# Blocks of nodes in a turned ring order, and the last projection and norm inside the mean stage, one block a lap

**Profile.** How to read it: one execution, slowest core, us unless ns; L and a number is a source line. 1 busy time by engine, 2 the same in 40 slices (tenths; PEclk the granted TensorE clock), 3 DMA queues, 4 the chain that set the end, 5 groups by cost and what they waited for, 6 DMA issues and landing times. The chain is left out here.

```text
span 2880.5 us, 54312 instructions
## 1 busy us (share of the span) xinstructions
PE 2160.0 (75%) x10277; PEld 1523.8 (53%) x10278; DVE 1792.5 (62%) x3819; ACT 1364.1 (47%) x3451; POOL 1596.4 (55%) x1694
## 2 busy tenths in 40 slices
PE   8947888888888888888799995555556555656566
PEld 5524555555555555555688884333444443444344
DVE  5647877877878787786699996333333333333356
ACT  2224666666666666665455453333434334434333
POOL 0027667666767667664011114777777777777710
PEclk9959999999999999999899997777777778777877
DMA  4327777777777777774211102333333333333333
GB/s 151 136 92 227 218 218 219 221 216 218 219 220 220 217 222 215 218 218 131 65 35 35 36 31 62 106 105 105 105 105 105 105 105 105 105 105 105 104 90 113
DMA packets 168714, 405.26 MB, mean 141 GB/s; under 512 B 43815, under 2 KB 72064, under 8 KB 168674
## 3 DMA queue, kind: packets, MB, share of 16 engines
q0 software_dynamic: 106496, 328.31, 39.3%
q1 hardware_dynamic: 62178, 76.49, 8.5%
HBM read 376.82 MB, written 27.83 MB: 140 GB/s over the span
## 5 line engine op out<-in xcount | busy, mean ns | idle before, releaser
L949 POOL DMA_INDIRECT kv<-kv_rows,stage x832 | 788.8, 948 | 370.4 <-issue 248.6
L1487 PE MATMUL ps_mean<-r_buf,hot 128*128 x1664 | 577.6, 509 | 426.6 <-SPq L1392 395.6
L1420 POOL DMA_INDIRECT r_buf<-x_rows,r_stage x784 | 743.0, 948 | 245.3 <-issue 222.2
L1465 DVE TENSOR_TENSOR nodes<-nodes,ps_mean 128x256 f32 x832 | 350.5, 421 | 628.2 <-PE ps_mean L1487 573.9
L1487 PEld LDWEIGHTS ps_mean<-r_buf,hot 128*128 128x128 f32 x1664 | 401.0, 252 | 602.8 <-issue 532.6
L1443 ACT ACTIVATE hot<-iota_f,neg_loc 128x128 f32<-128x128 f32 x832 | 265.6, 389 | 586.7 <-PE ps_mean L1487 581.0
L1278 PE MATMUL ps_sum<-kv,hot_m 128*128 128x265 f32 x1664 | 510.3, 400 | 0.0
L1002 ACT ACTIVATE nodes<-ps_sum x832 | 328.3, 395 | 326.6 <-PE ps_sum L1278 238.9
L1259 PE MATMUL ps_q<-nodes,hot_t 128*128 x2496 | 375.9, 282 | 65.7 <-DVE kv L1067 32.2
L1067 DVE TENSOR_TENSOR kv<-kv,ps_q 128x512 f32<-128x512 f32 x416 | 273.1, 678 | 149.5 <-DMA kv<-kv_rows,stage 135.0
L1259 PEld LDWEIGHTS ps_q<-nodes,hot_t 128*128 128x128 bf16 x2496 | 240.5, 96 | 216.4 <-issue 128.2
(11 more groups left out here) (203 smaller groups left out, 2328.5 us busy)
## 6 DMA issues: line engine op xcount, KB each, us to landing
loc_all<-loc_rows SPq DMA_DIRECT2D x52, 512.0 KB
kv<-kv_rows,stage POOLq DMA_INDIRECT x832, 3.7
kv_rows<-kv_sb SPq DMA_DIRECT2D x10, 1280.0 KB, 5.7
r_buf<-x_rows,r_stage POOLq DMA_INDIRECT x784, 2.8
cut_in<-cut_rows SPq DMA_DIRECT2D x416, 8.1 KB
xt<-in_xT SPq DMA_DIRECT2D x10, 640.0 KB, 6.8
x_all<-in_x SPq DMA_DIRECT2D x24, 256.0 KB, 2.7
x_rows<-x_all POOLq DMA_DIRECT2D x24, 256.0 KB, 2.5
```

The source lines that it names most:

```text
L949: pool.indirect_dma_start(out=kv[:, par, g, j, 0:2 * F], out_offset=None, in_=e.kv_rows[:, :], in_offset=bass.IndirectOffsetOnAxis(ap=e.st ...
L1420: pool.indirect_dma_start(out=r_buf[:, at * F:(at + 1) * F], out_offset=None, in_=e.x1_rows[:, :], in_offset=bass.IndirectOffsetOnAxis(ap= ...
L1465: dve.tensor_tensor(dst, dst, ps_sum[:, g % 2, j, 0:F], ALU.add).then_inc(added, 1)
L1487: pe.matmul(ps_sum[:, g % 2, j, 0:F], hot[:, g % 2, j, :], r_buf[:, bass.ds(at * F, F)], start=True, stop=True).then_inc(summed, 1)
```

**Timings so far.**

| quantity | value |
|---|---|
| median of 3 runs | 2870.71 us |
| the profiled execution's own time | 2882.5 us |
| its span | 2880.5 us |
| PE busy | 2160.0 us (75%) |
| DVE busy | 1792.5 us (62%) |
| ACT busy | 1364.1 us (47%) |
| POOL busy | 1596.4 us (55%) |
| gathers of the mean stage (L1420), whole run | 784, 743.0 us busy, 948 ns each |
| granted TensorE clock, whole run | 0.894 of full speed |

**Computes.**

```python
src, dst = edges                                   # dst sorted
x1 = layernorm(x + L0(x, src, dst))                # attention over edges, then a feed-forward network
agg    = segment_sum(x1[src], dst, 6250)
counts = segment_sum(ones, dst, 6250)
mean   = where(counts > 0, agg / max(counts, 1), agg)
out    = layernorm(x1 + relu(mean @ W.T + b))      # last projection and norm
```

**Patch.**

- The blocks are no longer taken from 0 to 48 but from a first block on and round the ring. The first one is worked out in `build_tables` as the one at which the slots begun so far are furthest above the mean rate of slots per block. Slot tables, block numbers and the tile list (`src_tiles`, now doubled) are turned accordingly; steering by bank goes by the rank of a block in this order. About 45 small operations are added to `build_tables`.
- In lap `k + 4` of the mean stage the block of rank `k` goes through mean, transposes, product, bias, ReLU, x1, norm and store; the last one follows the last lap. `node_out` is gone. x1 is read from `x1_all` in SBUF, which now stays alive.
- The tables, the parameters and the first tile indices of the mean stage are loaded at the end of `node_ffn`'s queue.
- One PSUM bank holds two slots' sums, so VectorE waits for both products of a bank.
- One-hot matrices and the mean lie in the unused columns of `nodes`; the result of a block overwrites its sums there, and three stores take it out: a strip of rows first, and the other two behind it.

```diff
+OUT_AT = SLOT_GROUPS * (GS + 1)
+FIRST_AT = OUT_AT + 2 * WINS
+MEAN_TABLE = FIRST_AT + 1
+LAST_WIN = N_NODES - (WINS - 1) * P
+BEHIND = 4
...
         node_ffn(nc, e)
         edge_mean(nc, e)
-        node_out(nc, e)
...  build_tables, VectorE
+            order(dve.scalar_tensor_tensor(spin[:, 6:7], begin, float(WINS), spin[:, 5:6], ALU.mult, ALU.add))
+            order(dve.scalar_tensor_tensor(spin[:, 0:1], spin[:, 6:7], 64.0, win_no, ALU.mult, ALU.add))
+            order(dve.tensor_tensor(spin_diag, ...))
+            dve.wait_ge(spin_shown, 1)
+            order(dve.tensor_reduce(spun[:, 0:1], shown[:, 0, :], AX.X, ALU.max))
+            order(dve.tensor_scalar(first_hot, shown[:, 0, :], spun[:, 0:1], None, ALU.is_equal))
...
+            step(dve.scalar_tensor_tensor(wcol[:, 3:4], begin, first_begin[0:WINS], turn_slots, ALU.subtract, ALU.add))
...  edge_mean, SyncE
-                sp.dma_start(stage[:, u, :], e.src_tiles[:, bass.ds((r * RING_UNITS + u) * UNIT, UNIT)]
-                             ).then_inc(staged[u], 16)
+                sp.dma_start(stage[:, u, :], e.src_tiles[:, bass.ds(first_tile + (r * RING_UNITS + u) * UNIT, UNIT)]
+                             ).then_inc(e.staged[u], 16)
...
+            def store_rest(k, b):
+                sp.wait_ge(res_made, k + 1)
+                sp.reg_load(out_regs[b], out_entry(k))
+                win = sp.snap(out_regs[b][0], min_val=0, max_val=WINS - 1)
+                rest = sp.snap(out_regs[b][1], min_val=0, max_val=(WINS - 1) * P)
+                sp.dma_start(e.out[bass.ds(rest, P - LAST_WIN), :], region(win)[LAST_WIN:P, :]).then_inc(rest_out, 16)
+            def store(k, b):
+                sp.wait_ge(rest_out, 16 * (k + 1))
+                win = sp.snap(out_regs[b][0], min_val=0, max_val=WINS - 1)
+                for lo, hi in ((0, 96), (96, LAST_WIN)):
+                    sp.dma_start(e.out[bass.ds(win * P + lo, hi - lo), :], region(win)[lo:hi, :]).then_inc(res_out, 16)
+            def unit(r, u, first):
+                count_landed(r, u)
+                if first > STORE_AFTER:
+                    store(r * RING_UNITS + u - STORE_AFTER - 1, (u - STORE_AFTER - 1) % 2)
+                if first >= STORE_AFTER:
+                    store_rest(r * RING_UNITS + u - STORE_AFTER, (u - STORE_AFTER) % 2)
...  edge_mean, ScalarE
+            def lap(at, out, ends):
+                make_hot(at * RING, 0)
+                if ends:
+                    root(at - BEHIND - 1)
+                make_hot(at * RING + 1, 1)
+                if out:
+                    take_mean(at - BEHIND)
+                make_hot(at * RING + 2, 2)
+                if out:
+                    copy_turned(at - BEHIND)
+                make_hot(at * RING + 3, 3)
+            mean_laps(act, lap)
+            root(WINS - 2)
+            take_mean(WINS - 1)
+            copy_turned(WINS - 1)
+            root(WINS - 1)
...  edge_mean, VectorE
+            def take_y(k):
+                dve.wait_ge(y_mm, k + 1)
+                dve.tensor_tensor(y[:], ps_y[:, 0:F], e.bl_row[:], ALU.add).then_inc(out_d, 1)
+                dve.scalar_tensor_tensor(y[:], y[:], 0.0, x1, ALU.max, ALU.add).then_inc(out_d, 1)
+                dve.bn_stats(stats[:], y[:]).then_inc(out_d, 1)
+                dve.bn_aggr(mv[:, 0:2], stats[:]).then_inc(out_d, 1)
+            def finish(k):
+                dve.wait_ge(std_ready, k + 1)
+                dve.reciprocal(mv[:, 3:4], mv[:, 2:3]).then_inc(out_d, 1)
+                dve.tensor_scalar(region(win), y[:], mv[:, 0:1], mv[:, 3:4], ALU.subtract, ALU.mult).then_inc(res_made, 1)
+            def lap(at, out, ends):
+                add_sums(at * RING, 0)
+                if ends:
+                    finish(at - BEHIND - 1)
+                add_sums(at * RING + 1, 1)
+                add_sums(at * RING + 2, 2)
+                if out:
+                    take_y(at - BEHIND)
+                add_sums(at * RING + 3, 3)
...  edge_mean, TensorE
+            def lap(at, out, ends):
+                sum_group(at * RING, 0)
+                sum_group(at * RING + 1, 1)
+                if out:
+                    turn_mean(at - BEHIND)
+                sum_group(at * RING + 2, 2)
+                if out:
+                    product(at - BEHIND)
+                sum_group(at * RING + 3, 3)
```

More of the change, by code:

```diff
@@ L58 @@
 SLOT_GROUPS = SLOTS // GS
+OUT_AT = SLOT_GROUPS * (GS + 1)
[3 more added lines that the diff above has]
+BEHIND = 4
+assert NW >= F + P and (TILES + WINS - 1) * (LAPS - BEHIND) <= WINS * LAP * (LAPS - 1) and LAPS - BEHIND == WINS - 1
 assert TILES_PAD % UNIT == 0 and UNITS % RING_UNITS == 1 and HELD > WINS + GS and HELD & (HELD - 1) == 0
@@ L147, in build @@
         e.cnt_rec = e.sb("cnt_rec", [P, WINS], F32, top)
+        e.x1_all = e.sb("x1_all", [P, WINS * F], F32, top)
+        e.mean_table = e.sb("mean_table", [1, MEAN_TABLE], I32, top)
+        e.r_stage = e.sb("r_stage", [P, RING_UNITS, UNIT], I32, top)
+        e.wt_sb = e.sb("wt_sb", [P, FC, F], F32, top)
+        e.bl_row = e.sb("bl_row", [P, F], F32, top)
+        e.table_in = e.sem("table_in")
+        e.staged = [e.sem(f"r_staged{u}") for u in range(RING_UNITS)]
+        e.out_par_in = e.sem("out_par_in")
         node_ffn(nc, e)
         edge_mean(nc, e)
-        node_out(nc, e)
 def build_tables(nc, e):
@@ L171, in build_tables @@
         in_both = e.sb("in_both", [P, SC, P], F32, ctx)
+        spin_diag = ended[:, 0:4 * WINS].rearrange("p (k w) -> p k w", w=WINS)
+        first_hot = in_lo[:, 0, 0:WINS]
+        of_first = in_lo[:, 1:4, 0:WINS]
         key = e.sb("key", [P, SC, P], F32, ctx)
@@ L201, in build_tables @@
         mean_tables_out = e.sem("mean_tables_out")
+        order_d = e.sem("order_d")
+        spin_shown = e.sem("spin_shown")
+        ranks_summed = e.sem("ranks_summed")
+        regions_summed = e.sem("regions_summed")
+        regions_copied = e.sem("regions_copied")
+        out_listed = e.sem("out_listed")
         block = ctx.enter_context(nc.Block())
@@ L243, in step, with order @@
                 dve.wait_ge(tab_d, done[0])
+            ordered = [0]
+            def order(ins):
+                ordered[0] += 1
+                ins.then_inc(order_d, 1)
+                dve.wait_ge(order_d, ordered[0])
             step(dve.tensor_copy(edge_dst[:], ed[:, :, P::P - 1]))
@@ L253, in _ @@
             step(dve.tensor_scalar(wcol[:, 2:3], wcol[:, 1:2], wcol[:, 0:1], 1.0, ALU.subtract, ALU.max))
-            dve.wait_ge(tab_pe, 2)
-            step(dve.tensor_copy(wcol[:, 3:4], ps_w[0:WINS, 2:3]))
+            win_no = e.neg_part[0:WINS]
+            order(dve.tensor_copy(spin[:, 2:3], wcol[:, 0:1]))
+            order(dve.tensor_scalar(spin[:, 3:4], win_no, -1.0, None, ALU.mult))
+            order(dve.tensor_scalar(rank_col[:, 4:5], e.ident_f[0:WINS, WINS - 1:WINS], -float(WINS), 1.0, ALU.mult, ALU.add))
@@ new lines, in _ @@
+            order(dve.tensor_scalar(rank_col[:, 5:6], e.ident_f[0:WINS, 0:1], -float(WINS), 1.0, ALU.mult, ALU.add))
+            dve.wait_ge(tab_pe, 2)
+            begin, used = spin[:, 1:2], spin[:, 4:5]
+            order(dve.tensor_copy(begin, ps_w[0:WINS, 2:3]))
+            order(dve.tensor_copy(used, ps_w[0:WINS, 3:4]))
+            order(dve.tensor_tensor(spin[:, 5:6], used, win_no, ALU.mult))
+            order(dve.scalar_tensor_tensor(spin[:, 6:7], begin, float(WINS), spin[:, 5:6], ALU.mult, ALU.add))
@@ new lines, in _ @@
+            order(dve.tensor_scalar(first_hot, shown[:, 0, :], spun[:, 0:1], None, ALU.is_equal))
+            order(dve.tensor_tensor(of_first, shown[:, 1:4, :], first_hot.unsqueeze(1).to_broadcast([P, 3, WINS]),
+                                    ALU.mult))
+            order(dve.tensor_reduce(spun[:, 1:4], of_first, AX.X, ALU.add))
+            first_begin, first_tile, first_no = (spun[:, k:k + 1] for k in range(1, 4))
+            wraps, turn_slots, rank, is_last = (rank_col[:, k:k + 1] for k in range(4))
@@ new lines, in _ @@
+            order(dve.tensor_tensor(wraps, spin[:, 3:4], first_no[0:WINS], ALU.is_lt))
+            order(dve.tensor_tensor(turn_slots, wraps, used, ALU.mult))
+            order(dve.scalar_tensor_tensor(rank, wraps, float(WINS), spin[:, 3:4], ALU.mult, ALU.add))
+            order(dve.tensor_scalar(is_last, rank, first_no[0:WINS], float(WINS - 1), ALU.subtract, ALU.is_equal))
+            order(dve.tensor_scalar(spun[:, 4:5], first_no, -1.0, float(WINS), ALU.mult, ALU.add))
+            order(dve.scalar_tensor_tensor(wcol[:, 7:8], is_last, spun[0:WINS, 4:5], rank_col[:, 4:5], ALU.mult, ALU.add))
@@ L257, in _ @@
+            order(dve.tensor_scalar(win_step[:], e.ones[0:WINS, :], wcol[:, 7:8], None, ALU.mult))
+            step(dve.scalar_tensor_tensor(wcol[:, 3:4], begin, first_begin[0:WINS], turn_slots, ALU.subtract, ALU.add))
             step(dve.tensor_tensor(wcol[:, 4:5], wcol[:, 3:4], wcol[:, 2:3], ALU.add))
@@ L261, in _ @@
```

(207 more changed lines are left out.)

228 lines of the change are left out of this document (51 added, 177 removed).

**Outcome.** Run time went down by 3.4%.

The changed kernel takes 2773.94 us, the median of 4 runs (2768.20 to 2777.32), against 2870.28 us for the kernel before in 4 runs (2869.66 to 2880.01). The ratio is 0.9655, with a 95% interval of 0.9628 to 0.9681: 96 us less. It was forecast at 2766 us in a range of 2748 to 2794 us.

A forecast was written before the change was run, and what follows sets the result against it. The prediction took GpSimd's gather issue, about 1.23 us each, to bound the mean stage. Removed 124 us, less 14 left at the end, plus 3 for staging, less 8 for tables, gave 105 us gained: 2766 us, range 2748 to 2794.

The forecast's parts named there:

- GpSimd's gathers pace the stage and the other engines have room: Mean stage: GpSimd issues gathers about 1.23 us each; a 16-slot lap lasts 19 to 20 us, leaving other engines idle time.
- the time behind the mean stage falls from 124 to 14 us: After the mean stage: about 124 us removed; the last block's 8 us chain and two dependent 3 us stores stay.
- the gathers keep their pace: Mean stage: output work fits in the laps' idle time under the gathers; the sum has no term for slower gathers.
- the table building costs 8 us: Table building: some 35 small dependent VectorE operations and a TensorE round trip added, some 8 us in the open.
- early staging saves 3 us: Before the mean stage: staging its first indices in the stage before saves perhaps 3 us.
- the attention keeps its time: Edge attention: same number of slots and gathers in another order, so no change expected.
- waits between the engines in a lap could give it all back: Mean-stage laps: engines fall behind, gathers wait for buffers; 2.5 us more in 48 laps, about 2885 us; slower given 0.02.

**Why the prediction was right, and which of its terms were not.**

The forecast was 2766 us, and 2773.94 us were measured, within the range. The main cause is the one that it named: the mean stage is paced by GpSimd, which issues a gather about every 1.25 us, so the last projection and norm of a block cost next to nothing there, while before they ran alone for 123.7 us behind it. With the same work put back behind the mean stage, without any x1 or parameter load, the kernel took 2856.71 us: 83 us of the gain are the overlap. The rest is what that kernel gained on the kernel before: 13 us against its 2870.28 us, or 21 us in the series timed together with it, in which the kernel before took 2877.63 us. Its stage behind the mean stage took 104 us in place of 123.7 us, without the loads and at a higher granted clock (1.00 against 0.76 between 2800 and 2840 us); no run separates these two.

- **That GpSimd's gathers pace the stage and the other engines have room:** right. The 784 gathers take 985.8 us from first to last with the output work in the laps, 978.8 us without it, and 980.7 us in the kernel before. The 5.1 us more than before are just what the gathers themselves grew by (748.1 against 743.0 us busy).
- **That the time behind the mean stage falls from 124 to 14 us:** right in kind, but the 14 us are mis-sized by about 5 us. From the last slot product to the end it is 18.6 us (2757.1 to 2775.7), where it was 126.6 us (2753.9 to 2880.5), so 108.0 us came off in place of 110. The forecast took one block's chain (8 us) and two dependent stores (6 us) as if they stood alone. In the kernel with no output work in the laps, where they do, the same stretch is 13.1 us (2753.5 to 2766.6); with the work in the laps and only the stores of the other blocks left out it is 16.0 us (2755.1 to 2771.1). So the forecast left out what the blocks before still have under way:
  - The queue of stores, 2.6 us. SyncE stores the last six blocks in turn, each store waiting for the one before, 3.5 us a block. The last block's store goes out 3.4 us behind its result, against 0.8 us in the other two kernels.
  - VectorE's order, 1.7 us. It takes bias, x1 and norm of the block before (L1696 at 2756.25 us) ahead of the last sums, which end 4.1 us behind the start of the last slot product (2761.18 us) instead of 2.4 us.
  - TensorE's clock, 1.2 us. The last block's two transposes and four matmuls take 0.69 and 2.07 us, against 0.44 and 1.13 us in the kernel with no output work in the laps.

  The last sum, result and store of the kernel with no output work in the laps, and the result and store of the one without the other blocks' stores:

```profile
2755.43 0.42 DVE L1681 TENSOR_TENSOR nodes<-nodes,ps_mean 128x256 f32 x1 [0.15 <-DVE nodes L1681]
...
2761.36 0.41 DVE L1708 TENSOR_SCALAR nodes<-y,mv_o 128x256 f32 x1 [0.16 <-DVE mv_o L1706]
2762.60 0.39 SPq L1559 DMA_DIRECT2D out<-nodes  x1
```

```profile
2765.92 0.41 DVE L1709 TENSOR_SCALAR nodes<-y,mv_o 128x256 f32 x1 [0.16 <-DVE mv_o L1707]
2767.16 0.39 SPq L1559 DMA_DIRECT2D out<-nodes  x1
```

  The granted clock of these transposes and matmuls (the view by windows: PE busy, PEld, DVE, ACT, POOL, clock, DMA share, GB/s; first the changed kernel, then the one without output work in the laps):

```profile
2762.00:2766.00 4.00, 2.67 (x6) 1.37 (x6) 0.78 (x3) 0.39 (x1) 0.00 (x0) 0.50 0.13 35
```

```profile
2756.00:2759.00 3.00, 1.57 (x6) 0.88 (x6) 0.33 (x1) 0.89 (x2) 0.00 (x0) 0.97 0.00 0
```

  A granted clock of 0.50 is 1.2 GHz, 0.97 nearly 2.4 GHz. TensorE had stood idle 4.44 us ahead of these transposes in the first and 2.75 us in the second. In a lap the same four matmuls took 1.03 us.
- **That the gathers keep their pace:** nearly. First to last gather took 5.1 us more than before, a term that the forecast set to zero. With the stores left out the gathers stayed long (mean 952 ns, against 954 ns); with all the output work of the laps left out none was over 956 ns between 1900 and 2740 us. So it is in the main the arithmetic, and the timeline points to VectorE (last section).
- **That the table building costs 8 us:** it costs 4.7 us by the first attention gather (205.0 to 209.7 us); the four other kernels that build the same tables have 208.7 to 210.5 us.
- **That early staging saves 3 us:** 4.0 us (426.3 to 422.3 us between the last attention gather and the first mean gather); the four other kernels, which stage as early, have 423.0 to 423.7 us.
- **That the attention keeps its time:** it took 4.0 us less in the one pair of traces, and the four other kernels have 1130.4 to 1133.1 us against 1134.4 us, the one with the blocks in their old order 1130.8 us. So the order did not matter here, and with one trace of before the rest can't be told from the spread between runs.
- **That waits between the engines in a lap could give it all back:** they did not. Everything in the laps costs 9 us in the traces, 14 us between medians, not the 120 us (2.5 us in each of 48 laps) at which this way was priced; to give the 105 us back 2.2 us a lap would have been enough.

In the traces the sum is -106.6 + 5.1 + 4.7 - 4.0 - 4.0 = -104.8 us, against a forecast of -110 + 8 - 3 = -105 us. That the two agree so closely is luck: the misses of single terms, up to 5 us each, cancel. The forecast then took this gain, read from an execution of 2882.5 us, off a median of 2870.71 us. From the execution itself it would have come to 2777.5 us, and the profiled execution of the changed kernel took 2777.32 us. Between the medians the gain is 96 us, and 2773.94 us lies 8 us above the forecast; the median of the kernel before was 2870.28 us in one series and 2877.63 us in another. Where its profiled execution lost the 12 us stays open, as it is the only trace of that kernel.

The part that looks like bookkeeping is needed for the gain as the kernel stands, with one block a lap and the rest one at a time. With the blocks in their old order a block is surely complete only 15 laps behind its rank: the first block alone has 114 slots, and the first 13 together have 417, which end only in the 27th lap of 16. Then 12 blocks are left behind the last lap, 6.24 us each at a granted clock of 0.50, and the kernel took 2830.44 us. Taken in pairs, as 49 blocks were in 104 us where all the work stood behind the mean stage, they would cost some 25 us in place of 75 us by estimate; no run shows it. So the 56 us between the two orders are not the price of the order alone.

**What to carry to other kernels.**

Where one engine's issue sets the pace of a stage, a later stage whose input becomes complete piece by piece can run inside it, if the order of the pieces is chosen so that one is complete in every lap; price the gain by the time that the later stage stands alone in the chain, not by its loads. Then look at what is left behind the last lap: there each piece costs its whole serial chain, and a queue that kept up in the laps (here the paired stores) still has to drain. Before a forecast is compared with medians, see how far the profiled execution lies from them.

**What the runs showed of the hardware that was not expected.**

Some gathers are stretched by a VectorE addition of two tensors in SBUF. Between 1900 and 2740 us of the changed kernel 34 of 668 gathers took 0.987 us or more, all others 0.975 us or less. Of the 34, 31 ran beside the addition of x1 (L1699, both tensors in SBUF). Where that addition began 0.06 to 0.26 us ahead of the gather, the gather took 1.19 to 0.99 us, and each time it ended 0.82 us behind the end of the addition; where it began 0.29 us or more ahead or at least 0.04 us behind, the gather took 0.96 us or less. None of the 34 overlapped an addition of slot sums (L1688, one input in PSUM), while 497 others did; 175 of these additions began 0.06 to 0.26 us ahead of a gather, and none of those gathers took over 0.96 us. The other three ran beside a final scaling (L1715, output and tensor input in SBUF) and took up to 1.07 us, but a scaling that began 0.09 us ahead stretched nothing. The 34 gathers together took 4.5 us more than 0.945 us each. No run took this addition away alone, so the cause rests on the pattern and on the kernel without output work, where no gather of 673 was long.

The Trainium skill, "SBUF — State Buffer", section "Who interferes with whom", says that a VectorE instruction with two SBUF inputs contends with a GpSimd instruction that reads SBUF, and that one with at most one SBUF input outside the 2-port modes does not. The trace agrees for the additions (1.19 us at most beside L1699, no long gather beside L1688). The Trainium skill, "SBUF — State Buffer", section "Summary: rules for kernel authors", lets the second one to issue block until the first finishes. The gather's end moves with the end of L1699, as above. The other way round the trace does not bear it out: an addition that began 0.04 us or more behind a gather took 0.43 us as everywhere, beside a gather of 0.95 us. In the kernel without the other blocks' stores and in the one with the old order, additions that began within 0.04 us of a gather's start took up to 0.49 us, and the gather its usual 0.95 us.
